# A Perceiver-style block: another order of products in self attention, and softmax sums of cross attention in blocks of four in odd batches

**Profiler page.** The page is one execution under the profiler, slowest core; times in us unless marked ns, Lnnn a source line. Parts: engine busy times, 40 slices in busy tenths (PEclk is TensorE's granted clock), DMA queues, the critical chain, the costliest instruction groups (busy, mean ns, idle before and its releaser), DMA issues. The chain is left out here.

```text
span 1605.2 us, 26251 instructions
## 1 busy us (share of the span) xinstructions
PE 1433.0 (89%) x10361; PEld 693.6 (43%) x10361; DVE 1072.8 (67%) x2094; ACT 727.8 (45%) x871; POOL 562.6 (35%) x449
## 2 busy tenths in 40 slices
PE   4787777599999999999999999999999877899887
PEld 3455446233333343334333333333333344566656
DVE  8667878767866666666666666666566137678684
ACT  1445543254455455555555555555555321233424
POOL 5213206233563533534534434434432023323120
PEclk9989888699999999999999999999999979799999
DMA  6000000031111121121121121022020000000000
GB/s 128 1 1 1 0 0 21 15 93 34 35 47 33 44 54 29 41 54 36 34 55 42 27 55 49 19 55 51 18 55 14 14 14 7 1 7 7 8 1 14
DMA packets 75780, 48.84 MB, mean 30 GB/s; under 512 B 39432, under 2 KB 66704, under 8 KB 75664
## 3 DMA queue, kind: packets, MB, share of 16 engines
q1 hardware_dynamic: 73776, 47.23, 11.9%
q10 hardware_dynamic: 1888, 0.01, 0.1%
HBM read 30.04 MB, written 1.18 MB: 19 GB/s over the span
## 5 line engine op out<-in xcount | busy, mean ns | idle before, releaser
L1426 ACT ACTIVATE cross_expd<-banks 128x1024 f32<-128x1024 f32 x384 | 387.0, 1024 | 409.7 <-PE banks L1494 408.1
L1511 PE MATMUL banks<-cross_expd,keys 128*64 128x512 f32 (+1 forms) x1664 | 399.5, 603 | 6.8 <-ACT cross_expd L1426 1.0
L1494 PE MATMUL banks<-ahead_q,ahead_ctx_T 64*128 64x512 f16 x3072 | 388.2, 378 | 3.3 <-ACTq L1393 1.6
L1106 DVE TENSOR_REDUCE ahead_part_max<-banks 128x1 f32<-128x512 f32 x256 | 175.8, 687 | 194.4 <-PE banks L1053 193.0
L1494 PEld LDWEIGHTS banks<-ahead_q,ahead_ctx_T 64*128 64x128 f16 x3072 | 152.7, 94 | 153.3 <-DMA ahead_q<-ahead_max_rows 26.7
L1511 PEld LDWEIGHTS banks<-cross_expd,keys 128*64 128x64 f32 (+1 forms) x1664 | 106.7, 136 | 184.7 <-issue 151.5
L1107 DVE TENSOR_REDUCE ahead_part_max<-banks 128x1 f32<-128x512 f32 x256 | 174.3, 681 | 0.0
L957 POOL TENSOR_TENSOR keys<-keys,context_mean 128x832 f32<-128x832 f32 x32 | 50.6, 1583 | 342.8 <-DVE context_mean L990 342.7
L1053 PE MATMUL banks<-ahead_ctx_T,ahead_q 64*128 64x512 f16 (+1 forms) x1024 | 151.6, 331 | 15.2 <-DVE ahead_part_max L1107 10.2
L966 POOL TENSOR_TENSOR context_rstd<-context_var,minus_half 128x13 f32<-128x13 f32 x32 | 77.7, 2428 | 171.8 <-DVE context_var L996 171.6
L1053 PEld LDWEIGHTS banks<-ahead_ctx_T,ahead_q 64*128 64x128 f16 x1024 | 42.7, 94 | 209.0 <-DVE ahead_part_max L1107 101.5
(11 more groups left out here) (265 smaller groups left out, 1984.2 us busy)
## 6 DMA issues: line engine op xcount, KB each, us to landing
ahead_q<-keys SPq DMA_DIRECT2D x120, 128.0 KB, 2.4
keys<-in_ctx SPq DMA_DIRECT2D x32, 384.0 KB
keys<-inverse_rows SPq DMA_DIRECT2D x64, 128.0 KB, 2.9
prep_x<-in_x SPq DMA_DIRECT2D x4, 256.0 KB, 4.7
li_a<-in_L_xattn_a_li_w SPq DMA_DIRECT2D x4, 256.0 KB, 4.4
ahead_q<-ahead_max_rows SPq DMA_DIRECT2D x64, 2.0 KB
attended<-in_L_ffn_expert_w SPq DMA_DIRECT2D x1, 1024.0 KB, 7.3
inverse_den<-attended SPq DMA_DIRECT2D x64, 2.0 KB, 2.0
```

Of the source, the lines that this page charges most:

```text
L1106: reduce(part_max[:, k, 0:1], bank, AX.X, ALU.max).then_inc(done, 1)
L1426: act.activation(expd[:, e:e + 2, 512 * (j % 2):512 * (j % 2) + 512], two, ACT.Exp, scale=SCORE_SCALE / QUERY_SCALE).then_inc(exp_done, 1)
L1494: last = nc.tensor.matmul(ps[:, SCORE + 2 * k + r, :], ctx_T[rows, slot_of(i), at:at + P], q[rows, slot_of(i), 512 * half:512 * half + 512 ...
L1511: last = nc.tensor.matmul(ps[CY * half:CY * half + CY, SUM, :], ctx_n[0:m, slot_of(i), j, :], expd[0:m, k, 512 * half:512 * half + 512], s ...
```

**Old kernel.**

| stretch of the span, us | what runs | TensorE | VectorE | ScalarE | GpSimd | granted clock |
|---|---|---|---|---|---|---|
| 80 to 140 | self attention | 47.25 | 44.36 | 30.06 | 13.85 | 0.87 |
| 140 to 200 | self attention | 47.72 | 47.56 | 29.39 | 13.78 | 0.89 |
| 200 to 260 | self attention | 46.23 | 47.67 | 28.13 | 14.62 | 0.91 |
| 260 to 320 | its end, start of cross attention | 34.33 | 44.37 | 14.02 | 25.74 | 0.69 |
| 600 to 1000 | cross attention | 395.94 | 260.25 | 210.90 | 162.38 | 1.00 |

**Task.**

```python
# B=32 batches, S=64 tokens, C=128, 16 heads of 32; context: 1601 rows of 64
def _mha(x, y, ..., causal):
    xn, yn = _ln(x, lnx_g, lnx_b), _ln(y, lny_g, lny_b)
    q = einsum('bsc,hcd->bhsd', xn, wq)
    k = einsum('btc,hcd->bhtd', yn, wk)
    v = einsum('btc,hcd->bhtd', yn, wv)
    a = softmax(einsum('bhsd,bhtd->bhst', q, k) * D ** -0.5, axis=-1)
    if causal:
        a = a * mask
    o = einsum('bhst,bhtd->bhsd', a, v)
    x_out = x + o @ li1_w + li1_b
    h = gelu(_ln(x_out, ln3_g, ln3_b) @ li2_w + li2_b)
    return x_out + h @ li3_w + li3_b

x = _ln(xx, ln1_g, ln1_b)
x = x + _mha(x, x, a1..., causal=True)      # self attention
x = _ln(x, ln2_g, ln2_b)
x = x + _mha(x, ctx, a2..., causal=False)   # cross attention
# then: linear attention, and a gated feed forward with ternary weights
```

**Patch.** In self attention the lists are put in another order: `scores3` comes before `hid2`, an item (a query product in the last group) stands between each `turn_probs` and its `sums`, and `features` comes earlier on ScalarE. The two residual additions of `apply3` become a stage `resid` at the start of the next list, the addition that empties the `mlp` bank becomes `take4`, ahead of `normalise2`, and `out0` waits for it instead of for `x3_ready`. The copy of `x3` that VectorE wrote with a second addition is made by GpSimd (`keep4`). In cross attention six tiles of exponentials are held instead of four, and in odd batches the first eight tiles are summed in two blocks of four. The products ahead move accordingly. Some weights and small tiles change places in SBUF. Cut to its core, the diff is:

```diff
-        ON_PE = """turn3 scores0 scores1 hid0 hid1 scores2 hid2 hid3 scores3 mlp turn_probs0 sums0 item0 turn_probs1 item1 item2
-                   sums1 out0 turn_probs2 item3 sums2 out1 turn_probs3 sums3 out2 out3 item4 turnq item5 item6 item7
+        ON_PE = """turn3 scores0 scores1 hid0 hid1 scores2 scores3 hid2 hid3 mlp turn_probs0 item0 sums0 turn_probs1 item1
+                   sums1 out0 turn_probs2 item2 sums2 out1 turn_probs3 item3 sums3 out2 out3 item4 turnq item5 item6 item7
                    item8 item9 item10 item11"""
-        ON_ACT = """turn3 exp0 exp1 hid0 hid1 hid2 hid3 exp2 probs0 exp3 features att0 item0 probs1 item1 item2 att1 probs2 item3
-                    att2 probs3 att3 item4 turnq item5 item6 item7 item8 item9 item10 item11"""
-        ON_DVE = """shift0 shift1 normalise0 shift2 normalise1 shift3 moments4 normalise2 normalise3 item0 item1 apply4 item2 item3
-                    moments5 apply5 start moments3 item4 item5 item6 apply3 item7 item8 item9 item10 item11"""
-        ON_POOL = "mask0 mask1 power4 mask2 mask3 power5 power3"
-        BEFORE = ("turn3", "hid", "mlp", "moments4", "apply4", "moments5", "apply5", "turnq", "power4", "power5")
+        ON_ACT = """turn3 exp0 exp1 hid0 hid1 hid2 hid3 exp2 features probs0 exp3 item0 att0 probs1 item1 att1 probs2 item2
+                    att2 probs3 item3 att3 item4 turnq item5 item6 item7 item8 item9 item10 item11"""
+        ON_DVE = """resid shift0 shift1 normalise0 shift2 normalise1 shift3 take4 normalise2 normalise3 moments4 item0 item1 apply4
+                    item2 item3 moments5 apply5 start moments3 item4 item5 item6 apply3 item7 item8 item9 item10 item11"""
+        ON_POOL = "mask0 mask1 mask2 mask3 power4 keep4 power5 power3"
+        BEFORE = ("turn3", "hid", "mlp", "resid", "take4", "moments4", "apply4", "keep4", "moments5", "apply5", "turnq", "power4", "power5")
...
-        LAST_ON_PE = """turn3 scores0 scores1 hid0 hid1 scores2 hid2 hid3 scores3 mlp turn_probs0 sums0 turn_probs1 sums1
-                        query0 query1 query2 query3 out0 turn_probs2 sums2 out1 turn_probs3 sums3 out2 out3 turned0 turned1 turnq"""
-        LAST_ON_ACT = """turn3 exp0 exp1 hid0 hid1 hid2 hid3 exp2 probs0 exp3 att0 probs1 att1 query0 query1 query2 query3
-                         probs2 att2 probs3 att3 turned0 turned1 turnq"""
-        LAST_ON_DVE = """shift0 shift1 normalise0 shift2 normalise1 shift3 moments4 normalise2 normalise3 means0 apply4 moments5
-                         variances0 apply5 start means1 query0 query1 query2 query3 moments3 turned0 turned1 variances1 long0 apply3"""
-        LAST_ON_POOL = "mask0 mask1 clear power4 mask2 mask3 centre0 power5 scale0 split0 centre1 power3"
+        LAST_ON_PE = """turn3 scores0 scores1 hid0 hid1 scores2 scores3 hid2 hid3 mlp turn_probs0 query0 sums0 turn_probs1 query1 sums1
+                        out0 turn_probs2 query2 sums2 out1 turn_probs3 query3 sums3 out2 out3 turned0 turned1 turnq"""
+        LAST_ON_ACT = """turn3 exp0 exp1 hid0 hid1 hid2 hid3 exp2 probs0 exp3 query0 att0 probs1 query1 att1 probs2 query2
+                         att2 probs3 query3 att3 turned0 turned1 turnq"""
...
+                        elif stage == "keep4":
+
+                            pool.wait_ge(x3_ready, x)
+                            pool.tensor_copy(w["x3"][:, bass.ds((x - 1) * GT, GT), :], x3[:, :, :]).then_inc(x3_kept, 1)
...
-                THIS, LATE = 14, 6
+                THIS, LATE = 14, 4
...
                             norms.apply(dve, x, 0, n0, xo).then_inc(n3_ready, 1)
-
-                            dve.wait_ge(n3_ready, x + 1)
-                            tt(xo[:, :, :], xo[:, :, :], x1(), ALU.add).then_inc(residual, 1)
-                            dve.wait_ge(residual, x * 2 + 1)
+                        elif stage == "resid":
+
+                            dve.wait_ge(n3_ready, x)
+                            tt(xo[:, :, :], xo[:, :, :], w["x3"][:, bass.ds(y * GT, GT), :], ALU.add).then_inc(residual, 1)
+                            dve.wait_ge(residual, y * 2 + 1)
                             tt(xo[:, :, :], xo[:, :, :], wide_row(w, "L0_xattn_a1_li3_b"), ALU.add).then_inc(residual, 1)
-                        elif stage == "moments4":
+                        elif stage == "take4":
                             dve.wait_ge(residual, x * 2)
                             dve.wait_ge(mlp_done, x)
-                            late(tt(xo[:, :, :], xo[:, :, :], four(SUMS), ALU.add))
+                            tt(xo[:, :, :], xo[:, :, :], four(SUMS), ALU.add).then_inc(mlp_taken, 1)
+                        elif stage == "moments4":
+                            dve.wait_ge(mlp_taken, x)
                             norms.moments(dve, late, xo)
                         elif stage == "apply4":
+                            dve.wait_ge(x3_kept, x)
                             late(norms.apply(dve, y, 1, xo, xo))
                             late(tt(xo[:, :, :], xo[:, :, :], wide_row(w, "L0_xattn_ln2_g"), ALU.mult))
                             tt(x3[:, :, :], xo[:, :, :], wide_row(w, "L0_xattn_ln2_b"), ALU.add).then_inc(x3_ready, 1)
-
-                            late(tt(w["x3"][:, bass.ds(y * GT, GT), :], xo[:, :, :], wide_row(w, "L0_xattn_ln2_b"), ALU.add))
...
-                                pe.wait_ge(x3_ready, x)
+                                pe.wait_ge(mlp_taken, x)
...
-    HELD = 4
-    SUMS_AFTER = {2: (0, 1), 4: (2, 3), 6: (4, 5), 8: (6, 7), 10: (8, 9), 12: (10, 11, 12)}
+    HELD = 6
+    SUMS_AFTER = ({2: (0, 1), 4: (2, 3), 6: (4, 5), 8: (6, 7), 10: (8, 9), 12: (10, 11, 12)},
+                  {4: (0, 1, 2, 3), 8: (4, 5, 6, 7), 10: (8, 9), 12: (10, 11, 12)})
...
-                for j in (0, 1, 2, 4, 6, 8, 10) if i % 2 else (0, 2, 4, 6, 8, 9, 10):
+                for j in (0, 1, 2, 4, 5, 6, 8, 9, 10) if i % 2 else (0, 2, 4, 6, 8, 9, 10):
                     before[j].append(next(at))
-                    if j in (2, 4, 6, 8, 10):
+                    if j in ((4, 8, 10) if i % 2 else (2, 4, 6, 8, 10)):
...
-        def held(i, tile):
-            return (tile + 2 * (i % 2)) % HELD
+        def held(x, tile):
+
+            return 2 * ((x * (PAIRS + 1) + tile // 2) % (HELD // 2)) + tile % 2
+
+        def sums_before(x, j):
+
+            t = min(j, TJ - 1) // 2 - HELD // 2
+            return x * TJ + 2 * t + 2 if t >= 0 else (x - 1) * TJ + min(2 * (t + PAIRS + 1) + 2, TJ)
...
-                            act.wait_ge(summed, x * TJ + (3 if j < 2 else 2 * (j // 2) + 2 if j < TJ - 1 else TJ))
+                            if sums_before(x, j) > 0:
+                                act.wait_ge(summed, sums_before(x, j))
...
-                            for k in SUMS_AFTER.get(j, ()):
+                            for k in SUMS_AFTER[i % 2].get(j, ()):
```

More of the change, by code:

```diff
@@ L100, in perceiver_kernel @@
         w["qkvz_b"] = sb("qkvz_b", [P, 4, C])
-        w["li2"] = {n: sb(f"li2_{n}", [P, FF]) for n in ("a1", "a2")}
-        w["li3"] = {n: sb(f"li3_{n}", [P, FT, C]) for n in ("a1", "a2")}
+        w["li2"] = {"a2": sb("li2_a2", [P, FF])}
+        w["li3"] = {"a2": sb("li3_a2", [P, FT, C])}
         w["query_fold"] = sb("query_fold", [P, H, 2, CY])
@@ L110, in perceiver_kernel @@
         w["next"] = sb("next", [P, P])
-        w["later"] = sb("later", [P, S])
         w["t1T"] = sb("t1T", [P, 2 * NX, P], F16)
@@ L130, in perceiver_kernel @@
             w["a1"]["li1"] = sb("a1_li1", [P, 4, C], F32, scope)
+            w["li2"]["a1"] = sb("li2_a1", [P, FF], F32, scope)
+            w["li3"]["a1"] = sb("li3_a1", [P, FT, C], F32, scope)
+            w["later"] = sb("later", [P, S], F32, scope)
             w["values"] = sb("values", [P, GB, H // 2, 2, D], F32, scope)
@@ L520, in latent_self_attention @@
         started, residual = sem("started"), sem("residual")
+        mlp_taken, x3_kept = sem("mlp_taken"), sem("x3_kept")
         x3_ready, q_normed, q_turned, q_taken = sem("x3_ready"), sem("q_normed"), sem("q_turned"), sem("q_taken")
@@ L549, in stages @@
             return named
-        LAST_ON_PE = """turn3 scores0 scores1 hid0 hid1 scores2 hid2 hid3 scores3 mlp turn_probs0 sums0 turn_probs1 sums1
-                        query0 query1 query2 query3 out0 turn_probs2 sums2 out1 turn_probs3 sums3 out2 out3 turned0 turned1 turnq"""
-        LAST_ON_ACT = """turn3 exp0 exp1 hid0 hid1 hid2 hid3 exp2 probs0 exp3 att0 probs1 att1 query0 query1 query2 query3
-                         probs2 att2 probs3 att3 turned0 turned1 turnq"""
-        LAST_ON_DVE = """shift0 shift1 normalise0 shift2 normalise1 shift3 moments4 normalise2 normalise3 means0 apply4 moments5
-                         variances0 apply5 start means1 query0 query1 query2 query3 moments3 turned0 turned1 variances1 long0 apply3"""
-        LAST_ON_POOL = "mask0 mask1 clear power4 mask2 mask3 centre0 power5 scale0 split0 centre1 power3"
```

(32 more changed lines are left out.)

**Forecast.** Self attention was taken as bound by no engine but by waits passing between them, cross attention by TensorE. Savings of 23 and 3 us, none behind, sum to 26 us: 1582 us predicted, range 1572 to 1595.

**After the run.** Run time went down by 2.3%.

The changed kernel took 1570.13 us (median of 4 runs, 1568.17 to 1571.18) beside 1608.53 us of the kernel before in the same series; the ratio is 0.9767, with a 95% interval of 0.9741 to 0.9793. That is 38.4 us less; 26 were forecast, and the time lies 1.9 us under the stated range. The profiled spans differ by 39.9 us (1605.2 to 1565.3).

What follows compares the result with a forecast made beforehand.

Steps and rivals of the forecast that it cites:

- 23 us in self attention: Self attention: 8 us in each of two passes gives 16, the last group about 5, the first 2.
- 3 in cross attention: Cross attention: 7 us from two fewer blocks in each of sixteen odd batches, less about 4 for waits.
- none behind: Stages behind cross attention: nothing changes there.
- the 2 us a pass taken off for VectorE: Self attention pass: up to 10 us gain counted as 8, as VectorE's own work, some 47 us, is then nearly the bound.
- up to 10 us: Self attention pass: gain from waits of 2.55 and 2.60 us gone, others of 2.95 and 3.27 shrunk, small ones filled.
- the wait of the output product for VectorE's normalised group: Self attention pass: TensorE's 2.60 us idle before the output product goes, as it waits for an addition that ends much earlier.
- one of three alike: Self attention: TensorE idles 2.55 us for gelu, 2.60 for the normalised group, 2.95 for copies; two go, the third shrinks.
- the 4 us taken back for waits: Cross attention: scores and maxima come closer together, so waits for exponentials and ring banks take back about 4 us.
- The price of a block: Cross attention on TensorE: opening a block costs about 0.22 us, a tile 0.86.

**Why the prediction was right in direction and too small.**

**The main cause.** Of the 39.9 us between the profiled spans, 29.0 came in self attention. There TensorE and VectorE waited for each other in turn; a pass through the loop took 58.08 us, with VectorE idle for 10.98 us in five waits, and takes 48.06 us now, with 1.80 us in two. VectorE's busy time hardly changed (45.69 to 44.95 us): it is now the engine that sets the pass. The largest single part is that the output product (`out0`) no longer waits until VectorE has normalised the whole group: with this one wait put back, a pass took 56.4 to 57.3 us again.

**Where the missing 14 us lie.** The prediction counted 23 us in self attention, 3 in cross attention and none behind, 26 in all. The spans differ by 29.0, 7.5 and 3.4. So the direction and the stages were right, and three terms of the sum were too small.

**The step that failed in self attention: the 2 us a pass taken off for VectorE.** The prediction added up waits to "up to 10 us" a pass and counted 8, because VectorE's own work, taken as some 47 us, would nearly be the bound. The 47 were the busy time of stretches of 60 us; a pass of 58.08 us holds 45.7. Nor did a floor of 47 call for the deduction, as a pass of 48.06 lies above it. So there was room for all 10: two passes gave 20.0 us where 16 were counted, the last group 6.1 instead of 5, the start 2.9 instead of 2.

**Which wait mattered most, and where the 10 us were luck.** The prediction counted the wait of the output product for VectorE's normalised group by the 2.60 us that TensorE idled in it, as one of three alike. With that wait alone put back, the changed kernel took 1595.1 instead of 1570.1 us, by ratios to the kernel before 1.3% of the time, and a pass 8.3 to 9.2 us more. TensorE then idled there for 7.2 us and not 2.60, and this came back on VectorE as 4.7 and 3.6 us of waiting for products that stood behind it in TensorE's list. In the old order TensorE came to the output product only 29.8 us behind the first scores of a pass, and so found little of the wait left; in the new order it came there after 23.1 us. The idle time of the old order was no measure of what the wait would cost in the new one. With the two residual additions put back before the last copies a pass took 50.0 and 51.4 us, 2.0 and 3.3 more (still 1.8 and 1.6 more where idle products held the clock at 1.00), and with TensorE's old order in the loop 50.6 and 51.0. So filling TensorE's gaps with other products was worth 2.5 to 2.9 us in the presence of the rest. These prices overlap: they add up to more than the 10 us. That the prediction's idle times came to the right 10 is therefore luck in part; the terms were not those of the runs.

**A term that was left out: TensorE's clock.** Before, the granted clock was 0.88 in a pass, part of the time 1.2 GHz and the rest 2.4; after, 1.00. In the kernel with the additions put back, a wait of 2.95 us is followed by scores that take 6.12 us instead of 3.67; with two idle products in that wait the scores took 3.67 us again and the pass shrank from 51.4 to 49.6 us. In the kernel before, idle products in two waits made a pass 1.2 us shorter, though the clock still was 0.94 and 0.97. So the clock's part of the 10 us is at least 1.2 by that run. It is at most some 2.7, by an estimate from the second of those passes: TensorE was busy there for 45.51 us, 3.96 of them in idle products, which leaves 1.5 us over the 40.08 at full clock, and these come on top of the 1.2. Its share in the new order was not measured alone. The Trainium skill says that TensorE scales its power with its utilization, "so it's important that matmuls execute back-to-back in batches" (Perfetto Trace Analysis, Matmul Optimizations); the 0.88 and 1.00 agree.

**The step that failed in cross attention: the 4 us taken back for waits.** The prediction set 0.22 us for opening a block, two blocks fewer in sixteen odd batches, 7 us, and took 4 back because waits for exponentials and for ring banks would grow. The price of a block was right: the shortest undisturbed odd batch went from 28.56 to 28.11 us, by 0.45 or twice 0.22. But the waits became fewer. The longest waits of TensorE between 400 and 1200 us, before (in total, times, longest one):

```profile
PE banks L1053 <- DVE ahead_part_max L1107: 4.2, 8, 1.2
PE banks L1474 <- DVE ahead_neg_max L1117: 2.2, 2, 1.1
```

The same view of the changed kernel:

```profile
PE banks L1492 <- DVE ahead_neg_max L1127: 1.4, 1, 1.4
PE banks L1063 <- DVE ahead_part_max L1117: 1.1, 2, 0.6
```

Odd batches took 28.56 to 29.13 us before, and nearly all of the later ones 28.11 to 28.15 after. The likely reason, which no run took apart, is that a block of four keeps TensorE busy for 3.65 us while VectorE works off the maxima; the prediction saw only that the products between blocks come closer together. That did cost in the two odd batches at the start in which VectorE also compares weights: they went from 30.85 and 30.37 to 31.41 and 31.33 us, and in the first of them TensorE waited 0.42, 0.90 and 1.41 us for maxima instead of 0.55, 0.17 and 1.23. Together cross attention fell by 7.5 us where 3 were counted. With blocks of two put back and six tiles still held, the kernel took 1580.3 us and cross attention 960.9, so the longer buffer by itself brought nothing.

**Behind cross attention.** The prediction had no change there, and 3.4 us of the difference lie there, in stages that the change leaves as they were. TensorE did the same 1748 instructions in 272.7 instead of 276.2 us, at a mean clock of 0.95 instead of 0.94. In all eight kernels the length of this part follows TensorE's busy time, from 324.4 us with 272.6 to 327.8 with 276.2. So the 3.4 us go with the clock. Why it was lower in some runs stays open: the changed kernel and its variants lie between 324.4 and 327.0 us, so it isn't shown that these 3.4 come from the change.

**What to carry to other kernels.**

When two engines wait for each other in turn, take the busier one's work in exactly one pass as the floor, and follow each wait around the ring: ask how long it would be if the other waits were gone, and what stands behind it in that engine's list. The idle time of the old order does not tell its price (2.60 us idle, 8.3 to 9.2 us a pass here). A bank that is emptied early, by a short operation of its own, freed more here than the reordering (2.5 to 2.9 us). Longer blocks on a bound engine can give its partners time; ask whether they loosen waits before counting what closer work between them costs.

**What the runs showed of the hardware.**

- TensorE fell to the lower clock behind waits of 2.5 to 3 us in some passes and not in others: the scores behind a wait of 2.95 us took 3.86 us in one pass and 6.12 in the next. In the kernel before it also fell behind a shorter one: behind a wait of 1.24 us a product that takes 1.02 us elsewhere took 2.07. In the changed kernel's passes, with waits of 1.5 us at most, the granted clock stayed at 1.00. So the length of one wait alone does not tell.
- Work added to TensorE in a wait made the pass shorter: 51.4 to 49.6 us by two idle products of about 1 us each (the pass before it, where the clock had hardly fallen, only 50.0 to 49.9), and 58.08 to 56.8 us by four.
- In the last group of the changed kernel VectorE took 3.69 us for four subtractions with a scale that take 1.12 us in its passes through the loop, while two operations of 1.58 and 1.57 us ran on GpSimd. The timeline of VectorE, then that of GpSimd:

```profile
235.74 3.69 DVE L469 TENSOR_SCALAR self_xo<-self_xo,self_mv_s,self_rstd_s 128x128 f32<-128x128 f32 x4 [0.59 <-POOL self_rstd_s L479]
```

```profile
235.60 1.58 POOL L967 TENSOR_TENSOR keys<-keys,context_mean 128x832 f32<-128x832 f32 x1
237.26 1.57 POOL L969 TENSOR_TENSOR keys<-keys 128x832 f32<-128x832 f32 x1
```

  The Trainium skill says that the two engines share a read port of SBUF, and that an operation of VectorE on two ports holds it alone (Perfetto Trace Analysis, Optimizing Scalar/DVE Operations). The coincidence agrees with it; no run here took the operations apart.
